# Stacks of query and key parts by larger transfers, normalisation by block transposes, and three score banks

## What was changed

The scratch has the feature of a head ahead of the head, so that one partition of a stack half is one contiguous row of 8 KB. The rows of the stacks are ordered so that a stack half is three loads (48, 32 and 16 partitions) in place of six; the stores go out per part and half, once the half is made. The stages of the next batch stand up to two half steps earlier, and `LEAD` moves four more maxima ahead of the attention, some of them into the block of the second norm. The value sums leave their bank by VectorE's transposes of 32x32 blocks, are divided there in the turned layout and turned back, where before they were copied, turned by TensorE, and multiplied by reciprocals that TensorE had turned back. The bank that this frees is a third bank for scores; the feed-forward sums move to banks 3 and 7.

```diff
-        qk_scr = nc.dram_tensor("qk_scr", (2, 3, D, L), BF16).ap()
+        qk_scr = nc.dram_tensor("qk_scr", (2, 3, DH, NH, L), BF16).ap()
...
-        Q_PARTS, K_PARTS = (0, 0, 1, 1, 0, 2), (0, 1, 0, 1, 2, 0)
+        RUNS = ((0, 3, 0), (3, 2, 1), (5, 1, 2))
...
-        rden = place("rden", [P, NT, 4])
-        rden_rows = place("rden_rows", [P, NT, 4, 32])
+        rden = place("rden", [P, L // 32])
+        ut = place("ut", [P, L // 32, 32])
...
+        FFN_BANK = (3, 7)
...
-        LEAD, UNITS, STEPS = 30, 4, 4 * G
+        LEAD, UNITS, STEPS = 34, 4, 4 * G
...
-        FIRST_SOME = (2, 1, 1)
+        FIRST_SOME = (2, 1, 2, 1, 1)
...
         IN_ATT = {4: ["moved", "xT"], 5: ["xcopy"], 6: ["xsplit"], 8: ["down"], 9: ["relu"], 11: ["up"], 12: ["resid"],
-                  13: ["squares"], 15: ["sum"], 16: ["rroot"], 18: ["rows"], 19: ["scale"], 20: ["affine"], 21: ["split"],
-                  23: ["q"], 24: ["qsplit"], 25: ["k"], 27: ["ksplit"]}
-        for g, halves in enumerate(((8, 9, 10, 12, 14), (16, 17, 18, 19, 20), (24, 25, 26, 27, 28))):
-            for h, name in zip(halves, ("ucopy", "den", "recip", "rec", "oscale")):
-                at = IN_ATT.setdefault(h, [])
-                at.insert(1 if at == ["squares"] else 0, f"{name}{g}")
-        MID = ["bank_left", "ucopy3", "outp0", "den3", "recip3", "outp1", "rec3", "oscale3", "outp2", "outp3", "va0", "va1",
-               "xtwo", "vcopy0", "back_sum", "va2", "va3", "back_rows", "vcopy1", "back_low", "before0", "gate0", "before1",
-               "hid0", "before2"]
+                  13: ["squares"], 15: ["sum"], 16: ["rroot"], 17: ["rows"], 18: ["scale", "affine"], 19: ["split"],
+                  21: ["q"], 22: ["qsplit"], 23: ["k"], 25: ["ksplit"]}
+        for g in range(G - 1):
+            IN_ATT.setdefault(8 * g + 8, []).insert(0, f"uturn{g}")
+            IN_ATT.setdefault(8 * g + 9, []).insert(0, f"unorm{g}")
+        MID = ["bank_left", "uturn3", "outp0", "unorm3", "outp1", "outp2", "outp3", "va0", "va1",
+               "xtwo", "vcopy0", "before0", "back_sum", "va2", "va3", "before1", "back_rows", "vcopy1", "back_low", "before2",
+               "gate0", "before3", "hid0", "before4"]
         for f in range(1, FC):
-            MID += [f"gate{f}", f"before{2 * f + 1}", f"hid{f}", f"before{2 * f + 2}"]
+            MID += [f"gate{f}", f"before{2 * f + 3}", f"hid{f}", f"before{2 * f + 4}"]
...
-                    st, parts = ((qst, Q_PARTS), (kst, K_PARTS))[w]
                     heads = slice(half * HH, half * HH + HH)
-                    sp.wait_ge(parts_stored[w], 16 * f + 16)
-                    for slot, part in enumerate(parts):
-                        src = qk_scr[w, part, half * P:(half + 1) * P].rearrange("(h d) l -> d h l", d=DH)
-                        sp.dma_start(st[DH * slot:DH * slot + DH, heads], src).then_inc(stack_loaded[half], 16)
+                    for slot, n, part in RUNS:
+                        src = qk_scr[w, part:part + 1, :, heads].broadcast_to([n, DH, HH, L]) if w == 0 else qk_scr[w, 0:n, :, heads]
+                        sp.dma_start((qst, kst)[w][DH * slot:DH * (slot + n), heads], src).then_inc(stack_loaded[half], 16)
                 def stacks(f, first):
                     for w in range(2):
-                        sp.wait_ge(qk_b2, 4 * f + 2 * w + 2)
-                        sp.dma_start(qk_scr[w].rearrange("t (c p) l -> p t c l", p=P), qks[w][:]).then_inc(parts_stored[w], 16)
-                    if not first:
-                        sp.wait_ge(score_ready, 64 * f - 32)
-                    stack(f, 0, 0)
-                    stack(f, 1, 0)
+                        for half in range(2):
+                            sp.wait_ge(qk_b2, 4 * f + 2 * w + half + 1)
+                            for part in range(3):
+                                sp.dma_start(qk_scr[w, part, :, half * HH:half * HH + HH].rearrange("d h l -> h d l"),
+                                             qks[w][:, part, half, :]).then_inc(parts_stored[w], 16)
+                        if not first and w == 0:
+                            sp.wait_ge(score_ready, 64 * f - 32)
+                            sp.sem_inc(passed_s, 1)
+                        sp.wait_ge(parts_stored[w], 96 * f + 96)
+                        sp.sem_inc(passed_s, 1)
+                        stack(f, w, 0)
                     if not first:
                         sp.wait_ge(score_ready, 64 * f)
+                        sp.sem_inc(passed_s, 1)
                     stack(f, 0, 1)
                     stack(f, 1, 1)
...
-                        pe.wait_ge(stack_loaded[h // HH], 192 * b + 192)
+                        pe.wait_ge(stack_loaded[h // HH], 96 * b + 96)
...
-                    if t >= 2:
-                        pe.wait_ge(exp_done, 64 * b + t - 1)
-                    pe.matmul(ps[:, 4 + t % 2, :], kst[0:KALL, 4 * g + j, kt * P:(kt + 1) * P], qst[0:KALL, 4 * g + j, :],
+                    if t >= 3:
+                        pe.wait_ge(exp_done, 64 * b + t - 2)
+                    pe.matmul(ps[:, 4 + t % 3, :], kst[0:KALL, 4 * g + j, kt * P:(kt + 1) * P], qst[0:KALL, 4 * g + j, :],
...
-                        pe.wait_ge(u_copied, G * b + g)
+                        pe.wait_ge(u_turned, G * b + g)
                     for j in range(4):
                         mm = pe.matmul(ps[32 * j:32 * j + 32, 7, :], vaug[:, kt, 4 * g + j, :], probs[:, s % NPR, j, :],
                                        start=(kt == 0), stop=(kt == 3), skip_group_check=True)
                     mm.then_inc(pv_done, 1)
-                def s_den(b, g):
-                    pe.wait_ge(u_copied, G * b + g + 1)
-                    if g >= 1:
-                        pe.wait_ge(o_scaled, G * b + g)
-                    for t in range(NT):
-                        mm = pe.transpose(ps[:, 6, t * P:(t + 1) * P], u[:, t * P:(t + 1) * P], ident[:])
-                    mm.then_inc(den_ready, 1)
-                def s_rec(b, g):
-                    pe.wait_ge(rden_spread, G * b + g + 1)
-                    for t in range(NT):
-                        mm = pe.transpose(ps[:, 6, t * P:(t + 1) * P], rden_rows[:, t, :, :].rearrange("p j r -> p (j r)"), ident[:])
-                    mm.then_inc(rec_ready, 1)
...
-                            pe.matmul(ps[:, 6 + m, :], ow[:, pw, f, m * P:(m + 1) * P], acts[:, 0, f % 2, :],
+                            pe.matmul(ps[:, FFN_BANK[m], :], ow[:, pw, f, m * P:(m + 1) * P], acts[:, 0, f % 2, :],
...
-                    nc.scalar.activation(probs[:, s % NPR, j, :], ps[:, 4 + t % 2, :], ACT.Exp, scale=SCALE).then_inc(exp_done, 1)
-                def u_copy(b, g):
-                    sc.wait_ge(pv_done, STEPS * b + 4 * g + 4)
-                    if g >= 1:
-                        sc.wait_ge(o_lo, G * b + g)
-                    nc.scalar.copy(u[:], ps[:, 7, :]).then_inc(u_copied, 1)
...
-                def s_recip(b, g):
-                    dve.wait_ge(den_ready, G * b + g + 1)
-                    src = ps[:, 6, :].rearrange("p (t j r) -> p t j r", t=NT, j=4)[:, :, :, DH]
-                    nc.vector.reciprocal(rden[:], src).then_inc(rden_ready, 1)
-                    dve.wait_ge(rden_ready, G * b + g + 1)
-                    nc.vector.tensor_copy(rden_rows[:], rden[:].unsqueeze(3).broadcast_to([P, NT, 4, 32])).then_inc(rden_spread, 1)
-                def s_oscale(b, g):
-                    dve.wait_ge(rec_ready, G * b + g + 1)
-                    nc.vector.tensor_tensor(u[:], u[:], ps[:, 6, :], ALU.mult).then_inc(o_scaled, 1)
-                    dve.wait_ge(o_scaled, G * b + g + 1)
+                def s_uturn(b, g):
+                    dve.wait_ge(pv_done, STEPS * b + 4 * g + 4)
+                    nc.vector.transpose(ut[:].rearrange("p n c -> p (n c)"), ps[:, 7, :]).then_inc(u_turned, 1)
+                def s_unorm(b, g):
+                    n = G * b + g
+                    dve.wait_ge(u_turned, n + 1)
+                    nc.vector.reciprocal(rden[:], ut[:, :, DH]).then_inc(rden_ready, 1)
+                    dve.wait_ge(rden_ready, n + 1)
+                    nc.vector.tensor_tensor(ut[:, :, 0:DH], ut[:, :, 0:DH], rden[:].unsqueeze(2).broadcast_to([P, L // 32, DH]),
+                                            ALU.mult).then_inc(u_scaled, 1)
+                    dve.wait_ge(u_scaled, n + 1)
+                    dve.wait_ge(o_lo, n)
+                    nc.vector.transpose(u[:], ut[:].rearrange("p n c -> p (n c)")).then_inc(u_back, 1)
+                    dve.wait_ge(u_back, n + 1)
                     nc.vector.tensor_copy(os_[:, 0, g, :], u[:]).then_inc(o_hi, 1)
                     if g == G - 1:
-                        dve.wait_ge(o_hi, G * b + g + 1)
+                        dve.wait_ge(o_hi, n + 1)
                         nc.vector.tensor_tensor(os_[:, 1, g, :], u[:], os_[:, 0, g, :], ALU.subtract).then_inc(o_lo, 1)
...
-                def s_ucopy(b, g):
-                    if g in (0, G - 1):
```

(38 more changed lines are left out.)

## The program it belongs to

```python
dWd = ((cond @ Wdd.T + bdd) * 0.1).reshape(B, 128, 256)     # weights of the adapter, per batch
dWu = ((cond @ Wdu.T + bdu) * 0.1).reshape(B, 256, 128)
down = relu(einsum('bld,bnd->bln', x, Wd + dWd) + bd)
x = x + einsum('bln,bdn->bld', down, Wu + dWu) + bu

x = x + a_alpha * attention(gamma * rmsnorm(x) + beta)       # gamma, beta, alpha from cond
x = x + f_alpha * swiglu(gamma2 * rmsnorm(x) + beta2)        # 256 -> 2 x 1024 -> 256

def attention(x):
    q, k, v = split(x @ W_q.T), split(x @ W_k.T), split(x @ W_v.T)
    attn = softmax(0.25 * einsum('bnqd,bnkd->bnqk', q, k), axis=-1)
    return einsum('bnqk,bnkd->bnqd', attn, v).transpose(...).reshape(b, l, dm) @ W_o.T
```

## The kernel as it stood

| what | before |
|---|---|
| median of 3 runs | 618.97 us (617.3 to 619.33) |
| the profiled execution | 619.2 us, span 617.4 us |
| TensorE matmul busy | 536.8 us (87%) |
| VectorE, ScalarE, GpSimd busy | 365.4 us (59%), 250.1 us (41%), 133.5 us (22%) |
| chain that ended last, by engine | PE 67%, DVE 12%, DMA 10% |
| row maxima, L1012 | 256 of 685 ns |
| loads of a stack, issue to landing (median) | `qst` 8.7 us, `kst` 12.3 us, 128 KB each |

### Profiler output for the unedited kernel

The page is one execution under the profiler, slowest core; times in us unless marked ns, Lnnn a source line. Parts: engine busy times, 40 slices in busy tenths (PEclk is TensorE's granted clock), DMA queues, the critical chain, the costliest instruction groups (busy, mean ns, idle before and its releaser), DMA issues.

```text
span 617.4 us, 8369 instructions
## 1 busy us (share of the span) xinstructions
PE 536.8 (87%) x2715; PEld 302.3 (49%) x2715; DVE 365.4 (59%) x645; ACT 250.1 (41%) x440; POOL 133.5 (22%) x120
## 2 busy tenths in 40 slices
PE   4999268088999889999999899999998999988896
PEld 3766146031344467744344677333466753225684
DVE  2444247086695667787865577777637777822322
ACT  2556232022565421156644311657513137672311
POOL 2211341140123002232220122324011220010231
PEclk9999668565899999999999899999999999999799
DMA  9996432980001494010018910100199001000001
GB/s 326 390 372 219 109 130 84 148 126 2 0 3 53 130 130 48 1 36 1 26 36 159 124 13 1 35 1 1 51 153 102 1 0 35 3 0 1 0 1 34
DMA packets 37511, 47.53 MB, mean 77 GB/s; under 512 B 6448, under 2 KB 34864, under 8 KB 35440
## 3 DMA queue, kind: packets, MB, share of 16 engines
q1 hardware_dynamic: 36912, 46.45, 33.7%
q0 software_dynamic: 576, 0.79, 0.5%
HBM read 37.62 MB, written 9.44 MB: 76 GB/s over the span
## 4 chain that ended last, share of the span: by engine, by line
PE 67%; DVE 12%; DMA 10%; issue 4%; SPq 3%; ACT 2%; POOL 1%; DVEq 0%; POOLq 0%; ACTq 0%
PE ps L635 10%; PE ps L734 10%; PE ps L660 9%; PE ps L650 8%; DMA kst<-qk_scr 5%; PE ps L739 5%; PE ps L484 5%; PE ps L716 4%; DVE negmax L1012 3%; PE ps L495 3%; PE ps L720 2%; DMA qk_scr<-ks 2%; ACT probs L833 2%; PE ps L602 1%; PE ps L670 1%
## 5 line engine op out<-in xcount | busy, mean ns | idle before, releaser
L1012 DVE TENSOR_REDUCE negmax<-ps 128x1 f32<-128x512 f32 x256 | 163.4, 685 | 66.7 <-PE ps L635 65.2
L833 ACT ACTIVATE probs<-ps 128x512 f32<-128x512 f32 x256 | 140.3, 597 | 110.1 <-PE ps L650 109.0
L635 PE MATMUL ps<-kst,qst 96*128 96x512 bf16 x256 | 99.2, 416 | 27.1 <-DMA kst<-qk_scr 21.1
L650 PE MATMUL ps<-qst,kst 98*128 98x512 bf16 x256 | 92.9, 393 | 7.0 <-ACT probs L833 4.6
L660 PE MATMUL ps<-probs,vaug 128*32 128x512 f32 x512 | 69.6, 616 | 3.8 <-ACT probs L833 3.8
L1199 POOL TENSOR_TENSOR acts<-act,acts 128x512 fp32r<-128x512 f32 x32 | 41.2, 1286 | 126.9 <-DVE acts L1088 126.9
L846 ACT ACTIVATE sg<-ps 128x512 f32<-128x512 f32 x32 | 19.1, 598 | 110.3 <-PE ps L739 110.3
L650 PEld LDWEIGHTS ps<-qst,kst 98*128 98x128 bf16 x256 | 23.4, 99 | 80.8 <-ACT probs L833 65.6
L635 PEld LDWEIGHTS ps<-kst,qst 96*128 96x128 bf16 x256 | 22.3, 100 | 73.9 <-DVE negmax L1012 36.7
L1086 DVE TENSOR_TENSOR act<-ps,sg 128x512 f32<-128x512 f32 x32 | 22.1, 692 | 34.3 <-PE ps L739 34.3
L734 PE MATMUL ps<-ys,gw 128*128 128x512 f32 x128 | 40.7, 440 | 1.7 <-ACT ys L825 1.7
(11 more groups left out here) (154 smaller groups left out, 706.5 us busy)
## 6 DMA issues: line engine op xcount, KB each, us to landing
dd_in<-in_L_cond_Wdd SPq DMA_DIRECT2D x8, 1024.0 KB, 7.2
dd_in<-in_L_cond_Wdu SPq DMA_DIRECT2D x8, 1024.0 KB, 7.6
qst<-qk_scr SPq DMA_DIRECT2D x48, 128.0 KB, 8.7
kst<-qk_scr SPq DMA_DIRECT2D x48, 128.0 KB, 12.3
qk_scr<-qs SPq DMA_DIRECT2D x4, 768.0 KB, 3.7
qk_scr<-ks SPq DMA_DIRECT2D x4, 768.0 KB, 4.6
xnat<-in_x SPq DMA_DIRECT2D x4, 512.0 KB, 5.8
out<-onat SPq DMA_DIRECT2D x4, 512.0 KB, 3.0
```

The costliest lines, as they stand in the source:

```text
L635: pe.matmul(ps[:, bank, :], qst[0:KMAX, h, t * P:(t + 1) * P], kst[0:KMAX, h, :], start=True, stop=True).then_inc(max_ready, 1)
L650: pe.matmul(ps[:, 4 + t % 2, :], kst[0:KALL, 4 * g + j, kt * P:(kt + 1) * P], qst[0:KALL, 4 * g + j, :], start=True, stop=True).then_inc(s ...
L833: nc.scalar.activation(probs[:, s % NPR, j, :], ps[:, 4 + t % 2, :], ACT.Exp, scale=SCALE).then_inc(exp_done, 1)
L1012: nc.vector.tensor_reduce(negmax[:, h, t:t + 1], ps[:, bank, :], AX_X, ALU.max, negate=True).then_inc(max_read, 1)
```

## Measured

Change in run time: +8.6%.

The changed kernel takes 672.3 us (median of 4 runs, 671.51 to 674.17) against 619.15 us before: the ratio is 1.0863, with a 95% interval from 1.0823 to 1.0902. It is slower by 53 us, where 587 us were forecast.

What follows compares the result with a forecast made beforehand. The prediction took TensorE's work and waits inside a batch to bound the kernel, VectorE only where row maxima set the pace early in a batch. Sum: 619 - 14 - 8 - 3 - 8 - 1 + 2, or 587 us, range 572 to 602.

Steps and rivals of the forecast that it cites:

- loads of 8 KB rows in place of 1 KB, with earlier stores: Loading the stacks: longer rows and stores begun a half earlier save 8 us at the front, about 1 us per later batch.
- four maxima moved ahead of the attention: Maxima moved from attention steps into the block before the feed-forward: save VectorE's pace, cost TensorE's, 1 us net gain.
- the transposes taken off TensorE: Normalisation: eight 128x128 transposes per head group leave TensorE's stream, saving 14 us with the short waits around them.
- a third bank gives 0.2 us in each of some 40 steps: Late attention steps: about a third of the waiting for scores behind the values comes back, 8 us in all.
- the earlier stages cost about 2 us: Next batch's earlier stages: shorter steps in which to hide their own latency, a loss of about 2 us.
- the way to a slower kernel: VectorE turns value sums late; values wait about 2 us in 16 groups: about 628 us; chance of slower by over 0.3%: 0.05.
- VectorE's new work per head group: Normalisation on VectorE: work per group stays near 2.5 us, with block transposes in place of copy and spread.
- the 0.7 us of a block transpose: Normalisation on VectorE: each of two block transposes takes about 0.7 us, like any 128x512 pass.

## Review

### Why the prediction was wrong

**The main cause.** The changed kernel took 672.3 us where 619.15 us were measured before and 587 us forecast. It is 53 us slower because its query stacks are loaded through a zero-stride axis of copies that stands outermost. The loads with three and two copies then run on few DMA engines: the 96 rows of 8 KB of one half take 14.6 us, with a median of 3 rows, later 2 and 1, running at a time. The stores of k, queued behind them, land 15 us after k is ready, and TensorE waits 61.4 us for the stacks where it waited 21.1 us. With the same rows loaded by six loads of 16 rows, and nothing else changed, the 96 rows took 5.6 us with 16 at a time, the wait fell to 22.9 us, and the kernel to 627.22 us: 45 of the 53 us. That it is the place of this axis, and not the zero stride wherever it stands, was not tested by a run.

The Trainium skill states this in DMA: Bandwidth & Descriptors, Rules for kernel authors: an outermost dimension smaller than 16, "e.g. a leading zero-stride broadcast of c copies — confines the whole DMA to at most c engines". The trace agrees, with 3 rows running for 3 copies against 16 for plain loads of 16 rows. The key loads of the same size were not hit: their 48 rows follow one another in the scratch at one step, without copies, and once they were issued up to 16 rows ran at once.

**The step that failed: that loads of 8 KB rows in place of 1 KB, with earlier stores, halve the wait for the stacks, by 8 us at the front and 1 us per later batch.** The forecast looked at the length of the rows and at the number of loads, and not at which axis of a transfer stands first. The spread of the loads turned a saving of 11 us into 40 us more wait (61.4 against 21.1 us).

With the query loads spread by plain loads and the four maxima back in their old places, the two halves of the step can be seen apart. In the three later batches TensorE's wait for the stacks, 6.3 us before, was gone, which is more than the 3 us forecast. At the front it was 16.1 us against 14.8 us before, where 8 us less were forecast. The chain there, in the kernel before (start us, us, what):

```profile
105.61 4.58 DMA qk_scr<-ks
...
110.21 0.30 SPq L373
...
122.12 1.03 PE ps L635 x2
```

and with spread loads and old places of the maxima:

```profile
108.41 0.58 SPq L381
...
111.51 5.40 DMA qk_scr<-ks
...
117.02 0.31 SPq L373
...
123.84 1.03 PE ps L641 x2
```

The loads did get faster: from the first issue of the key loads to the first matmul on the stack 6.8 us passed in place of 11.9 us. What the loads gained, the stores lost. Before, one store of all of k went out as soon as k was ready, and the key loads were issued 4.6 us after it. Now k's six stores stood behind six query loads in SyncE's queue: k was ready at 106.12 us, and the first store went out at 108.41 us. Each took some 0.58 us to issue, and the key loads were issued 6.8 us later than before. The single packets also show fewer of the stores' rows of 1 KB under way at a time: a median of 8 running, in the kernel before 16. The new stores have the eight heads of a half outermost; that this is the reason was not tested.

As to the length of the rows: while only query rows moved, 16 at a time, a row took 0.85 to 1.0 us in place of the 0.31 us that it took alone, and the stretches carried 128 to 134 GB/s, as the 1 KB rows of the kernel before did (127 and 128 GB/s). Once the key loads were under way too, with rows of the same 8 KB, the stretches carried 186 and 197 GB/s. So long rows alone did not make a stack load fast.

**That four maxima moved ahead of the attention gain 1 us net.** They cost 13 us: with the loads spread, the kernel took 627.22 us with the maxima early and 614.03 us with them in the old places. The forecast priced them as matmuls and reductions. But the first of them stands in TensorE's in-order stream ahead of the second norm's sums and waits for the stack, so the norm waits too. TensorE idled for 2.1 to 2.9 us in each of the three later batches, its granted clock fell after it (0.55 from 226.20 to 229.70 us in the second batch), and the 8 matmuls of the projection took 3.51 us there in place of 1.97 us. In the changed kernel as a whole this place made the late stack dearer: with the first maxima behind the norm, and the loads left on few engines, it took 652.73 us.

**That the transposes taken off TensorE give 14 us.** The matmuls went, and most of the time did not come back inside the attention. From the adapter's first transposes to the end of the last values the second batch took 53.0 us before and 51.9 us with the loads spread, 1.1 us less for three head groups' transposes, the third bank and four maxima fewer together. Part of what the matmuls left free shows up as waiting for VectorE's row maxima: over the whole program TensorE's matmuls waited 5.9 us for them before and 13.8 us with the loads spread, and 6.1 us in place of 1.8 us for the norm's root (waits: total us, times, longest us; the kernel before first).

```profile
PE ps L635 <- DVE negmax L1012: 5.9, 19, 0.7
PE ps L641 <- DVE negmax L999: 13.8, 29, 1.1
```

The new work stands ahead of the next batch's stages on VectorE. In the kernel with spread loads (start us, us, engine, line, operands, then the idle time before and its releaser):

```profile
176.69 0.39 PE L641 MATMUL ps<-kst,qst 96*128 96x512 bf16 x1 [1.05 <-DVE negmax L999]
...
187.86 0.72 DVE L1018 STREAM_TRANSPOSE ut<-ps 128x512 f32<-128x512 f32 x1 [1.64 <-PE ps L666]
...
188.50 0.12 DVE L953 TENSOR_SCALAR rst<-ps 128x4 f32<-128x4 f32 x1
...
188.70 1.03 POOL L1173 TENSOR_TENSOR rst<-rst,halves_neg 128x4 f32<-128x4 f32 x1 [3.81 <-DVE rst L953]
...
189.78 0.65 PE L588 MATMUL ps<-ident,rst 128*128 128x128 f32 x4 [1.45 <-POOL rst L1173]
```

Here a row maximum's matmul (L641) waits 1.05 us for VectorE. Later the mean of the norm (L953) stands behind a block transpose that itself waited 1.64 us for the values, and TensorE then waits 1.45 us for the root. In 10 us around these steps TensorE was busy 8.28 us (174 to 184 us), where the kernel before had 9.97 us (170 to 180 us). That VectorE would be the limit was named as the way to a slower kernel; it did happen, as a gain that was lost, and not as a loss. How much of the 14 us came back was not tested by a run of its own.

**That a third bank gives 0.2 us in each of some 40 steps.** The steps that gained, gained more, and they were few. In the last batch, which has no stages of a next one, a late step takes 2.57 us in place of 2.89 us, by the starts of its values' matmuls in the changed kernel and, below it, in the kernel before:

```profile
604.54 1.06 PE ps L663 x8
607.11 1.06 PE ps L663 x8
```

```profile
541.72 1.00 PE ps L660 x8
544.61 1.00 PE ps L660 x8
```

From its first to its last step that batch took 44.3 us in place of 47.2 us. In the second batch only four of the steps came to 2.56 or 2.64 us, one before; the steps that carry stages of the next batch took up to 5.75 us, up to 5.67 us before.

**That the earlier stages cost about 2 us.** They were needed where the maxima stand early: with the loads spread, the stages put back at their old half steps cost 19 us more (646.71 against 627.22 us), since k and with it the stack came later and TensorE waited 41.0 us in place of 22.9 us. With the maxima in their old places this was not measured.

What was right: VectorE's new work per head group (2.5 us; before it was 1.8 us in half of the groups, whose copy ran on ScalarE, which the forecast left out), the 0.7 us of a block transpose (0.71 us), and, once the loads were spread and the maxima put back, the direction: that kernel took 614.03 us, ratio 0.9891 with an interval of 0.9822 to 0.9960. It is 27 us above what was forecast. The front's 8 us did not come, and the transposes and the bank brought less than their 14 and 8 us; how the rest is shared between them no run separates.

### What to carry to other kernels

When a transfer is rewritten, read which axis stands outermost on both sides before counting bytes and descriptors; the copies that a zero-stride axis made here are made faster by several plain loads (an axis of copies further in was not measured). In the profile the sign of a badly spread transfer was a wait for it during which the DMA engines' busy share was low. Look at what comes ahead in the queue as well: a store cut into six paid for six issues here. And in an in-order stream the first instruction that needs a late transfer decides what else is late: put the work that does not need it ahead.

### What was not expected of the hardware

A load on few DMA engines does not only take long, it also holds up what is queued behind it: an issue of a store of k took up to 7.1 us on SyncE's queue, where 0.61 us is the median, and in the second batch the last store landed 7.0 us after its issue. With the query loads spread no issue of k's stores was held in that batch, and the last one landed in 4.4 us.

A row of 8 KB took 0.31 us while one to three were running and 0.85 to 1.0 us with 16 running, and the stretches with query rows alone carried 128 to 134 GB/s. With key loads under way the stretches carried 186 and 197 GB/s, and at the start of the changed kernel other loads moved 326 to 405 GB/s. Each plain query load fills 16 partitions and the first key load 48. What limits the stack rows, their source, their few partitions or something else, was not tested and stays open.

TensorE's clock fell to its lower level in the waits of the changed kernel. After 12.1 us of idle time in the second batch the next 16 small matmuls and 8 matmuls of the projection ran at a granted clock of 0.50 and took 3.41 and 3.76 us, against 1.95 and 1.97 us in the kernel before, so that the wait cost some 3 us more than its own length. The Trainium skill, TensorE: Matmul & The Clock Gate, Part 1, gives the same two levels, 1.2 and 2.4 GHz; the trace agrees, with 1.00 and 0.50.
